# Graph layer with expert step: a reordered opening, and 21 groups of edges in place of 25 in the first pass

**Profiler page.** How to read it: one execution, slowest core, us unless ns; L and a number is a source line. 1 busy time by engine, 2 the same in 40 slices (tenths; PEclk the granted TensorE clock), 3 DMA queues, 4 the chain that set the end, 5 groups by cost and what they waited for, 6 DMA issues and landing times.

```text
span 842.8 us, 14633 instructions
## 1 busy us (share of the span) xinstructions
PE 732.3 (87%) x5098; PEld 678.6 (81%) x5098; DVE 542.4 (64%) x1407; ACT 250.5 (30%) x685; POOL 504.9 (60%) x533
## 2 busy tenths in 40 slices
PE   2789999889999999999999999816599999999810
PEld 2579999788999999999999999715488888888810
DVE  6746666636656667666675664289677777777627
ACT  2811111111233333333333222442244444333300
POOL 1177777777777777777777777700455555555300
PEclk9989999959999999999999999855799999999955
DMA  8574444533344343445434365630122222222158
GB/s 249 170 242 130 135 126 129 117 107 105 104 118 117 112 118 113 118 116 162 116 111 114 112 206 164 205 121 0 37 77 76 77 76 75 77 76 75 52 189 279
DMA packets 63036, 103.29 MB, mean 123 GB/s; under 512 B 15226, under 2 KB 43855, under 8 KB 62836
## 3 DMA queue, kind: packets, MB, share of 16 engines
q0 software_dynamic: 24192, 66.09, 26.9%
q1 hardware_dynamic: 35186, 32.45, 12.1%
q10 hardware_dynamic: 3586, 3.80, 1.3%
HBM read 85.21 MB, written 17.09 MB: 121 GB/s over the span
## 4 chain that ended last, share of the span: by engine, by line
PE 68%; POOL 12%; DVE 7%; DMA 5%; issue 5%; SPq 2%; ACT 1%; ACTq 0%; POOLq 0%; DVEq 0%
PE bank L1268 16%; PE bank L429 15%; POOL e_w L416 11%; PE bank L542 9%; PE bank L531 4%; PE bank L1325 3%; PE bank L1332 3%; PE bank L448 2%; PE bank L564 2%; PE bank L454 2%; PE bank L476 2%; PE bank L479 2%; PE bank L463 2%; SPq L1434 2%; PE bank L575 2%
## 5 line engine op out<-in xcount | busy, mean ns | idle before, releaser
L416 POOL DMA_INDIRECT e_w<-xn_rows,c_src x392 | 378.0, 964 | 152.8 <-issue 115.8
L429 PEld LDWEIGHTS bank<-spare,e_w 128*128 128x128 f32 x1568 | 193.8, 198 | 18.0 <-issue 13.3
L429 PE MATMUL bank<-spare,e_w 128*128 128x64 f32 x1568 | 193.1, 278 | 12.4 <-DMA e_w<-xn_rows,c_src 12.4
L1289 POOL DMA_INDIRECT aggT<-xn_rows,from_row x56 | 58.5, 1045 | 113.3 <-PE bank L1346 57.2
L614 DVE TENSOR_TENSOR aggT<-aggT,bank 128x128 f32 x98 | 27.7, 283 | 112.1 <-PE bank L429 71.5
L1268 PE MATMUL bank<-xT_parts,aggT_parts 128*128 x224 | 84.4, 387 | 2.3 <-DVE aggT_parts L1384 2.2
L1365 ACT ACTIVATE aggT<-bank,e_b 128x128 f32<-128x128 f32 x224 | 60.8, 383 | 85.2 <-PE bank L1332 85.2
L1295 POOL DMA_INDIRECT expert_results<-aggT,to_row x56 | 55.5, 990 | 34.3 <-DVE aggT L1395 26.1
L1268 PE MATMUL bank<-mix_w_parts,aggT_parts 128*128 x224 | 74.1, 342 | 0.0
L1382 DVE CAST aggT_parts<-aggT 128x256 fp32r<-128x256 f32 (+1 forms) x112 | 39.6, 354 | 37.7 <-ACT aggT L1365 31.9
L542 PE MATMUL bank<-xT,mix_w 128*128 128x128 f32 x400 | 61.7, 277 | 0.0
(11 more groups left out here) (221 smaller groups left out, 1348.3 us busy)
## 6 DMA issues: line engine op xcount, KB each, us to landing
e_w<-xn_rows,c_src POOLq DMA_INDIRECT x392, 2.8
q_w<-in_L_ffn_W SPq DMA_DIRECT2D x4, 1024.0 KB, 6.1
e_w<-in_L_ffn_W SPq DMA_DIRECT2D x4, 1024.0 KB, 5.8
xn_rows<-e_w SPq DMA_DIRECT2D x5, 640.0 KB, 3.3
q_w<-xn_rows SPq DMA_DIRECT2D x25, 128.0 KB, 2.3
xn_rows<-q_w SPq DMA_DIRECT2D x25, 128.0 KB
xres<-in_x SPq DMA_DIRECT2D x4, 640.0 KB, 8.8
e_w<-expert_results SPq DMA_DIRECT2D x5, 512.0 KB, 6.7
```

Source lines behind the costliest of these rows:

```text
L416: pool.indirect_dma_start(out=ring[c % RING], out_offset=None, in_=xn_rows[:, :], in_offset=bass.IndirectOffsetOnAxis(ap=c_src[:, c:c + 1] ...
L429: ins = pe.matmul(win(g)[:, m * WIN:(m + 1) * WIN], ring[s][:, m * P:(m + 1) * P], onehot[:, g % HOTS, j, :], start=(j == 0 and m == 0), s ...
L1289: pool.indirect_dma_start(out=xg[:, b, :], out_offset=None, in_=xn2_rows[:, :], in_offset=bass.IndirectOffsetOnAxis(ap=from_row[:, 2 * i + ...
```

**Starting point.**

| | before |
|---|---|
| median of 3 runs | 848.59 us (847.7 to 848.8) |
| profiled execution, its own time | 844.72 us |
| its span | 842.8 us |
| PE busy | 732.3 us (87%) |
| POOL busy | 504.9 us (60%) |
| DVE busy / ACT busy | 542.4 us (64%) / 250.5 us (30%) |
| mean granted PE clock | 0.926 |
| granted clock from 50 to 60 us | 0.70 |
| granted clock from 60 to 170 us | 1.00 |
| granted clock from 170 to 180, 180 to 190, 190 to 200 us | 0.61, 0.54, 0.97 |

**Task.**

```python
xn = layernorm(x)                                   # x: 3125 nodes x 256
# graph part: 50,000 edges, sorted by dst
msgs = edge_weight[:, None] * xn[src]
agg = segment_sum(msgs, dst)
h = (1.0 + eps) * xn + agg
gnn = relu(h @ w1 + b1) @ w2 + b2
# linear attention part
Q, K = elu(xn @ Wq) + 1, elu(xn @ Wk) + 1           # 8 heads of 32
KV = K^T v per head, v = xn @ Wv
msg = (Q KV) / (Q . sum(K)) @ Wm
mix = xn + layernorm(relu(concat(xn, layernorm(msg)) @ W1) @ W2)
x = x + gnn + mix
out = x + experts(layernorm(x))                     # 8 experts, the best 2 for each node
```

**Change tried.** In the opening VectorE first takes the moments of all chunks of x; ScalarE now normalises chunks 0 to 3 and VectorE the last; the scaled copy into `aggT` moves from ScalarE to VectorE; the edge work comes after the moments; the last two chunks are stored in the order 4, 3. A gather waits for its own tile's transpose instead of all. The weights of the graph MLP are loaded first, and the others one by one with the steps. The first pass takes a group after each tile except at places 1, 2, 9 and 17; these four groups go to the first steps of the second pass.

```diff
-    STEP_GROUPS = [2, 2, 2, 2] + [3 if n % 2 == 0 else 2 for n in range(NT - 5)] + [3, 3, 3, 3, 3]
+    SKIPPED = (1, 2, 9, 17)
+    GROUP_AFTER, FIRST = {}, NT - len(SKIPPED)
+    for t in range(NT + 1):
+        GROUP_AFTER[t] = [] if t == 0 or t in SKIPPED else [sum(len(v) for v in GROUP_AFTER.values())]
+    STEP_GROUPS = [3, 4, 3, 3] + [3 if n % 2 == 0 else 2 for n in range(NT - 5)] + [3, 3, 3, 3, 2]
...
+    EARLY_MLP = (FIRST - 1 - READY) // CH + 1
... sp_prologue
-        for c in range(CHUNKS):
-            sp.wait_ge(S["xs_ready"], (c + 1) * NB)
+        for c in (*range(CHUNKS - 2), CHUNKS - 1, CHUNKS - 2):
+            sp.wait_ge(S["xs_last" if c == CHUNKS - 1 else "xs_ready"], NB if c == CHUNKS - 1 else (c + 1) * NB)
             sp.dma_start(xn_rows[c * NB * P:(c + 1) * NB * P, :]...
... act_prologue
+        def normalise(c):
+            act.wait_ge(S["ln_shift"], c + 1)
+            for t in tiles_of(c):
+                act.activation(xs[:, t, :], xres[:, t, :], ACT.Identity, scale=rstd[:, t:t + 1], bias=shift2[:, t:t + 1]).then_inc(S["xs_ready"], 1)
...
-            act.activation(aggT[:, :, c * NB * P:(c + 1) * NB * P], xT[:, :, c * NB * P:(c + 1) * NB * P], ACT.Copy, scale=eps1[:, 0:1]).then_inc(S["agg_set"], 1)
...
+        for c in range(CHUNKS - 1):
+            root(c + 1)
+            normalise(c)
+        for c in range(CHUNKS):
+            turn(c)
+            if c == CHUNKS - 3:
+                keep_columns(0, c_loc)
+                keep_columns(1, c_w)
+        keep_columns(2, c_dst)
+
+    def set_sums(dve, c):
+        nodes = slice(c * NB * P, (c + 1) * NB * P)
+        dve.wait_ge(S["xT_done"], (c + 1) * NB)
+        dve.tensor_scalar(aggT[:, :, nodes], xT[:, :, nodes], eps1[:, 0:1], None, ALU.mult).then_inc(S["agg_set"], 1)
... dve_prologue
         moments_of(0)
+        for c in range(1, CHUNKS):
+            moments_of(c)
+            shift_of(c - 1)
+        last = slice((CHUNKS - 1) * NB, NT)
+        dve.wait_ge(S["ln_std"], CHUNKS)
+        dve_link(dve, dve.reciprocal(rstd[:, last], std[:, last]))
+        for t in tiles_of(CHUNKS - 1):
+            dve.tensor_scalar(xs[:, t, :], xres[:, t, :], mv[:, t, 0:1], rstd[:, t:t + 1], ALU.subtract, ALU.mult).then_inc(S["xs_last"], 1)
+        dve.wait_ge(S["edge_cols"], 1)
+        dve.tensor_copy(c_src...).then_inc(S["src_ready"], 1)
         dve.wait_ge(S["edges_loaded"], 144)
... sp_graph
-            if t == 2:
-                for w, v in rest:
-                    sp.dma_start(w, v, allow_slow_non_contiguous=True).then_inc(S["rest_loaded"], 16)
+            if 2 <= t < 2 + len(rest):
+                w, v = rest[t - 2]
+                sp.dma_start(w, v, allow_slow_non_contiguous=True).then_inc(S["mlp_loaded" if t < 5 else "rest_loaded"], 16)
... pool_graph
-        pool.wait_ge(S["xs_T"], NT)
         pool.wait_ge(S["xn_stored"], 16 * CHUNKS)
         for c in range(NCH):
+            if c < NT:
+                pool.wait_ge(S["xs_T"], c + 1)
... pe_graph, first pass
             if t > 0:
                 sum_kx(t - 1)
-                pe_group(pe, t - 1)
+            for g in GROUP_AFTER[t]:
+                pe_group(pe, g)
... pe_graph, second pass
             if i == 0:
+                pe_group(pe, here[2])
                 times_wm()
                 pe.wait_ge(S["kv_steps"], 2)
-            for g in here[2:]:
+            for g in here[2 + (i == 0):]:
                 pe_group(pe, g)
```

More of the change, by code:

```diff
@@ L55, in graph_layer @@
     RING, HOTS, WINS = 32, 4, 3
-    STEP_GROUPS = [2, 2, 2, 2] + [3 if n % 2 == 0 else 2 for n in range(NT - 5)] + [3, 3, 3, 3, 3]
-    assert KH == 2 and E % 16 == 0 and FULL == GROUPS - 2 and sum(STEP_GROUPS) + NT == GROUPS
+    SKIPPED = (1, 2, 9, 17)
[3 more added lines that the diff above has]
+    STEP_GROUPS = [3, 4, 3, 3] + [3 if n % 2 == 0 else 2 for n in range(NT - 5)] + [3, 3, 3, 3, 2]
+    assert KH == 2 and E % 16 == 0 and FULL == GROUPS - 2 and sum(STEP_GROUPS) + FIRST == GROUPS
     H1 = a["L0_mix_W1"].shape[1]
@@ L156, in graph_layer @@
     mT, den, mzT = halves(eb2[:, 6 * D:7 * D]), eb2[:, 7 * D:8 * D], halves(eb2[:, 0:D])
+    EARLY_MLP = (FIRST - 1 - READY) // CH + 1
     def mlp_bank(t):
-        return bank[7] if t < 5 else bank[1] if t == NT - 1 else bank[6]
+        return bank[7] if t < EARLY_MLP else bank[1] if t == NT - 1 else bank[6]
     def g1T(t):
-        return halves(eb2[:, 6 * D:7 * D] if t < 5 else eb2[:, 4 * D:5 * D] if t == NT - 1 else eb2[:, 3 * D:4 * D])
+        return halves(eb2[:, 6 * D:7 * D] if t < EARLY_MLP else eb2[:, 4 * D:5 * D] if t == NT - 1 else eb2[:, 3 * D:4 * D])
     logits = sb("logits", [P, NT, NE])
@@ L171, in graph_layer @@
         "first_loaded", "rest_loaded", "edges_loaded", "pads", "w_cleared", "consts", "masks", "dve", "src_cast", "edge_rows", "edge_cols", "src_ready", "cols_ready", "flag_ready",
-        "ln_var", "ln_std", "sp_past", "xs_ready", "xs_T", "xT_done", "xn_stored", "eps_ready", "agg_set",
+        "ln_var", "ln_std", "ln_shift", "xs_last", "mlp_loaded", "sp_past", "xs_ready", "xs_T", "xT_done", "xn_stored", "eps_ready", "agg_set",
         "kv_steps", "kv_sums", "pe_kq", "kq_min", "kq_exp", "kq_ready", "kx_acc", "den_sum", "den_ready",
@@ L268, in turn, with keep_columns @@
                 act.activation(xT[:, :, t * P:(t + 1) * P], halves(T_BANKS[t % 3][:, 0:D]), ACT.Copy).then_inc(S["xT_done"], 1)
-            if c == 0:
-                act.wait_ge(S["eps_ready"], 1)
-            act.wait_ge(S["xT_done"], (c + 1) * NB)
-            act.activation(aggT[:, :, c * NB * P:(c + 1) * NB * P], xT[:, :, c * NB * P:(c + 1) * NB * P], ACT.Copy, scale=eps1[:, 0:1]).then_inc(S["agg_set"], 1)
+        def keep_columns(n, t):
+            act.wait_ge(S["edge_cols"], n + 2)
+            act.activation(t[:, :].rearrange("p (g j) -> p j g", j=CH), bank[3 + n][:, 0:NCH].rearrange("p (j g) -> p j g", j=CH), ACT.Copy).then_inc(S["cols_ready"], 1)
         root(0)
@@ L294, in moments_of, with shift_of @@
             ins.then_inc(S["ln_var"], 1)
-        def normalise(c):
+        def shift_of(c):
+            tiles_ = slice(c * NB, (c + 1) * NB)
             dve.wait_ge(S["ln_std"], c + 1)
-            dve_link(dve, dve.reciprocal(rstd[:, c * NB:(c + 1) * NB], std[:, c * NB:(c + 1) * NB]))
-            for t in tiles_of(c):
-                dve.tensor_scalar(xs[:, t, :], xres[:, t, :], mv[:, t, 0:1], rstd[:, t:t + 1], ALU.subtract, ALU.mult).then_inc(S["xs_ready"], 1)
+            dve_link(dve, dve.reciprocal(rstd[:, tiles_], std[:, tiles_]))
+            dve.scalar_tensor_tensor(out=shift2[:, tiles_], in0=mv[:, tiles_, 0], scalar=-1.0, in1=rstd[:, tiles_], op0=ALU.mult, op1=ALU.mult).then_inc(S["ln_shift"], 1)
         dve.memset(r_w[FULL:FULL + 2, :], 0.0).then_inc(S["w_cleared"], 1)
         moments_of(0)
+        for c in range(1, CHUNKS):
[7 more added lines that the diff above has]
+        dve.wait_ge(S["edge_cols"], 1)
+        dve.tensor_copy(c_src[:, :].rearrange("p (g j) -> p j g", j=CH), bank[2][:, 0:NCH].rearrange("p (j g) -> p j g", j=CH)).then_inc(S["src_ready"], 1)
         dve.wait_ge(S["edges_loaded"], 144)
@@ L309, in dve_prologue @@
         dve.tensor_reduce(r_stat[g, 1:2], r_loc[g, :], AX.X, ALU.max).then_inc(S["edge_rows"], 1)
[L310 to L313, removed]
         dve.wait_ge(S["first_loaded"], 16 * 5)
-        dve.tensor_scalar(eps1[:, :], eps1[:, :], 1.0, None, ALU.add).then_inc(S["eps_ready"], 1)
-        dve.wait_ge(S["edge_cols"], 1)
-        dve.tensor_copy(c_src[:, :].rearrange("p (g j) -> p j g", j=CH), bank[2][:, 0:NCH].rearrange("p (j g) -> p j g", j=CH)).then_inc(S["src_ready"], 1)
+        dve_link(dve, dve.tensor_scalar(eps1[:, :], eps1[:, :], 1.0, None, ALU.add))
+        set_sums(dve, 0)
+        set_sums(dve, 1)
         dve.wait_ge(S["edge_cols"], 5)
@@ L329, in dve_prologue @@
         dve.tensor_scalar(far[:, 1:2], far[:, 0:1], -1.0, 1.0, ALU.mult, ALU.add).then_inc(S["flag_ready"], 1)
[L330 to L333, removed]
+        set_sums(dve, 2)
         dve.tensor_tensor(b2sum[:, :], row_b2[:, :], row_gb2[:, :], ALU.add)
@@ L338, in turn @@
             for t in tiles_of(c):
-                pe.wait_ge(S["xs_ready"], t + 1)
+                if t < (CHUNKS - 1) * NB:
+                    pe.wait_ge(S["xs_ready"], t + 1)
+                else:
+                    pe.wait_ge(S["xs_last"], t - (CHUNKS - 1) * NB + 1)
                 if t >= 3:
@@ L344, in turn, with edge_turn @@
                 ins.then_inc(S["xs_T"], 1)
[L346 to L349, removed]
         corner = ident[0:GROUPS, 0:GROUPS]
-        for n, t in enumerate((r_src, r_loc, r_w, r_dst)):
+        def edge_turn(n, t):
             for j in range(CH):
@@ L354, in pe_prologue @@
             ins.then_inc(S["edge_cols"], 1)
[L355 to L358, removed]
+        pe.wait_ge(S["masks"], 1)
+        pe.wait_ge(S["src_cast"], 1)
+        edge_turn(0, r_src)
+        for c in range(CHUNKS):
+            if c == CHUNKS - 2:
```

(74 more changed lines are left out.)

**Estimate beforehand.** The prediction took the GpSimd gather stream to set the end of the graph part, so the first gather's earlier start was the gain: 848.6 - 11.6 + 1.5 (clock cost) = 838.5 us, range 833 to 844.

**Effect.** Faster: a run takes 0.64% less time than it did.

The changed kernel took 840.37 us (median of 7 runs, 839.49 to 843.96), and the kernel before on the same chip 847.70 us (7 runs, 845.96 to 849.01). The ratio is 0.9936, 95% interval 0.9914 to 0.9958. A second series gave 839.67 us beside 845.96 us, 0.9916 (0.9894 to 0.9938). The medians differ by 7.3 and 6.3 us, and the first interval reaches from 3.6 to 7.3 us, the second from 5.2 to 9.0. So the change gains 6 to 7 us; 10.1 were forecast.

The account below looks back on a forecast made before the run.

Parts of the forecast that it names:

- The bound: Graph part: 392 gathers issued by GpSimd, one each 1.27 us, set the end, so the gain is what the first gather gains.
- no slack from group 31 on: Second pass: TensorE's work from group 31 just keeps the gathers' pace; some 20 us at clock 0.54 would cost 9 us.
- the same groups to the same steps: From group 31 on both kernels deal alike except at the very end, so TensorE's work there is the same.
- The new dealing saves nothing: First pass, 21 groups instead of 25: TensorE waits in the second pass's first steps instead, which saves nothing more.
- the first term: Opening: the first gather starts near 26.3 us, 11.6 us earlier, and the last near 522.5 us.
- VectorE's moments: Opening: all moments first, 8.16 + 4 x 2.2 us, and about 0.5 us for each of four small shifts, gives 19 us.
- ScalarE's normalisation of five tiles: Opening: 2.1 us, estimated from ScalarE's copies, so the fourth chunk is normalised by 21.1 us.
- from there to the first gather: End of opening: 4.2 us for the last store, and 1 us since two chunks are stored together.
- a low clock at TensorE's waits: First steps of the second pass: the clock that falls at such a wait may cost 1 to 2 us at the end.

**Why the prediction was right in its mechanism and too large in its size.**

**What sets the measured gain.** The main cause is the start of the gather stream: the new opening lets the first of the 392 gathers go at 29.7 us instead of 38.0, 8.2 us earlier (28.8 us in a second profile), and the kernel became 6 to 7 us faster (847.7 to 840.4, and 846.0 to 839.7 in a second series). With the new opening alone, and the groups dealt as before, it took 839.2 us beside 847.1 of the kernel before: the whole gain. With only the groups dealt anew it took 848.6 beside 847.1, no gain. And with the changed kernel's first gather held back by 11.5 us it took 851.75 us, 11.4 more (8.8 between the two profiled executions).

TensorE's clock rose too: the median of the mean granted clock is 0.918 over 29 executions of the kernel before and 0.929 and 0.927 in the two series of the changed one. It is not what brings the gain, for the kernel with the late gathers had 0.926 and took 851.75 us. But the last gather starts only 4.9 and 5.7 us earlier in the two profiles, and how much of the rest of the 6 to 7 us is the clock's was not isolated.

**The bound was named rightly, with one step too simple.** The prediction said that the gathers, one each 1.27 us, set the end of the graph part, and that TensorE, which keeps nearly the same pace, has no slack from group 31 on. The held-back start shows it: the last gather came 9.0 us later, the router's first operation 9.0, and TensorE's work made up none of that. The prediction also took it that from group 31 on both kernels deal the same groups to the same steps. From the fifth step on they deal the same number, but the groups of each step are one further along (34 to 36 in the fifth step, where it was 33 to 35), and the last step has one fewer. So after the change TensorE waits for a gather for the last time at 212.7 us (with only the groups dealt anew at 235.3), and its own work from there ends at 534.2 us, 2 us behind the last landing; before, it waited at the last group for 2.05 us, and that group took it 3.38 us, where it now does two in 3.68. A still earlier stream need not bring its full gain any more: in a second profile of the changed kernel the last gather started 0.8 us earlier and TensorE's last two groups 0.4 us later.

**The new dealing saves nothing, as forecast.** The prediction said that taking four groups from the first pass only moves TensorE's wait into the first steps of the second. With only the groups dealt anew TensorE's waits for gathers grew from 12.4 to 14.4 us, and the kernel gained nothing; nor is the whole change (840.4 and 839.7 us) faster than the new opening alone (839.2). In the two profiles of the changed kernel the waits were 14.8 and 11.0 us, and the granted clock was 0.59 to 0.84 in each stretch of 10 us from 160 to 200 us, where before it was 0.61 and 0.54 for 20 us.

**The step that missed is the size of the first term.** The prediction had the first gather at 26.3 us, 11.6 us earlier; it came at 29.7, 8.2 us earlier. The sum went wrong in three places. VectorE's moments were counted as 8.16 + 4 x 2.2 us with no wait for x; in truth it waited 0.6 us longer for the first chunk, 1.7 for the second and 0.7 for another, and although its own work went 1 us quicker than counted, the fourth chunk's shift was there at 20.96 us instead of 19. ScalarE's normalisation of five tiles took 2.57 us, not 2.1 (its copies out of PSUM were taken for it); the last tile was ready at 23.5 us, not 21.1. And from there to the first gather 6.2 us passed, not 5.2: a store landed after 5.3 us in the median, where it was 3.3 when they were spread over the opening. 2.0 + 0.5 + 1.0 make the missing 3.4 us, to within rounding.

**A second term was missing.** That the stream keeps its old pace was taken for granted. It took 499.5 us instead of 496.2, so that its last gather started 4.9 us earlier, not 8.2. The first nine gathers now run beside scaled copies into `aggT` by VectorE, which ScalarE made before the change, and a gather that meets one takes 0.2 to 1.2 us longer. In the five profiles with early gathers the stream took 499.3 to 500.1 us; with the gathers held back behind those copies it took 496.9. About 1.4 of the 3.3 us fall on these nine; the rest is spread over the stream in small steps, and no run here isolates it. The prediction allowed 1.5 us for a low clock at TensorE's waits; no run isolates that cost. That it stood where this missing term belongs brought the forecast of 838.5 us nearer to the measured 840.4 by luck.

**What the profiled execution adds.** In it the router starts 20.5 us behind the last gather's start instead of 17.7, because a VectorE operation of 0.41 us stands for 3.44 us until GpSimd's subtraction is over. The last step now holds two groups, so VectorE's update of the last tile's row comes behind the addition of group 96 (at 534.0 us, after the last gather; before the change at 532.2, ahead of it), and GpSimd starts only then. With three groups in the last step the operation fell to 0.42 us and the profiled execution from 842.95 to 839.24 us; the medians, 839.67 and 839.34, hardly differ. The collision, and the clock of the profiled execution of before (0.926, where that kernel's median is 0.918), go the right way to explain why the profiles show a gain of 1.9 us where the medians show 6 to 7; neither is a term of the median that could be shown.

**What to carry to other kernels.**

Where one stream of equal pieces runs from the opening to the end of a stage, price a change by when that stream starts and by its pace, and test it by holding the start back: if the end moves with it, the stream's start is what counts. Then look which engine waits for which at the end, for the gain lasts only until the other engine's own work sets the end. When an opening is packed tighter, price it again by its loads and stores; the old idle time of an engine hid the wait for both. An engine's work that now runs beside the stream belongs in the sum, even if it lies on another engine.

**What the runs showed of the hardware.**

VectorE and GpSimd hold each other up for certain operations. A VectorE TENSOR_SCALAR from SBUF to SBUF (128x256 float32, 0.41 us) that started during a GpSimd TENSOR_TENSOR of 4.49 us took 3.44 us and ended 0.17 us behind it, while a VectorE operation that reads PSUM beside SBUF (0.48 us) and a BATCH_NORM_STATS2 (0.43 us) kept their times at 539.0 and 539.6 us beside the same subtraction. The other way round, a gather issued by GpSimd took 1.14 to 2.17 us instead of 0.95 beside a 128x1280 TENSOR_SCALAR of 0.87 us. The Trainium skill, page "SBUF — State Buffer", section "Who interferes with whom", says that a `tensor_scalar` in a mode that uses both ports takes the port pair shared with GpSimd for the whole instruction, and that the later of the two blocks fully; the 3.44 us agree. It also says that issue order decides who blocks. For gathers the trace shows otherwise: the one that started at 35.51 us, 0.39 us ahead of VectorE's copies, took 1.39 us, and the copies kept their time (0.84 us each, 0.89 with no gather beside them). Between the subtraction and the 0.41 us operation, once the pair is taken, the short operation pays for the rest of the 4.49 us one, and the loss depends on a shift of one or two microseconds in where it lands.
